# Attention on one core: the value product of a quad in one run, a ring of twelve probability tiles, other places for statistics and normalisation

### What does this kernel compute?

```python
# x: (16, 512, 256), already the layer-normalised input of attention; 16 heads of 16
q = (x @ wq).reshape(B, T, H, D)
lat = x @ w_down
k = (lat @ wk_up).reshape(B, T, H, D)
v = (lat @ wv_up).reshape(B, T, H, D)
q, k = _apply_rope(q, cos, sin), _apply_rope(k, cos, sin)
scores = jnp.einsum('bqhd,bkhd->bhqk', q, k) * scale
pages = jnp.arange(T) // 64
allowed = pages[None, :] <= pages[:, None]
attn = jax.nn.softmax(jnp.where(allowed, scores, finfo.min), axis=-1)
out = jnp.einsum('bhqk,bkhd->bqhd', attn, v).reshape(B, T, E)
return out @ wo
```

### Which lines change?

Before, a quad's PV steps stand apart: A after the quad's own B scores, B after its C scores, C after the next quad's A scores. After, all three stand together, behind the first two A scores of the next quad. The tiles of probabilities grow from ten to twelve, and are taken in turn over quads and batches, since two tiles of the next quad are written while the ten of this one are still to be read. A run's share of the turn is all put behind its C step, so that no other step falls between the three. The statistics and the normalisation of the next input get other places in the turn: statistics at 0.04 to 0.14 instead of 0.30 to 0.43, normalisation at 0.175 to 0.475 instead of 0.595 to 0.715.

```diff
--- before.py
+++ after.py
@@ -849,6 +849,15 @@
 
 GROUPS = "ABC"
 GROUP_BANKS = {"A": 4, "B": 4, "C": 2}
+FIRST_BANK = {"A": 0, "B": 4, "C": 8}
+QUAD_BANKS = 10
+EARLY_BANKS = 2
+PROBS = QUAD_BANKS + EARLY_BANKS
+
+
+def probs_tile(b, g, group, k):
+
+    return (QUAD_BANKS * (QUADS * b + g) + FIRST_BANK[group] + k) % PROBS
 
 
 def score_pieces(group, n):
@@ -877,8 +886,8 @@
            (0.18, ("K", 0)), (0.22, ("SWAP", 1)), (0.29, ("HIGH", 0)), (0.33, ("Q", 1)), (0.365, ("HIGH", 1)),
            (0.39, ("SPLIT", 0)), (0.40, ("K", 1)), (0.415, ("SPLIT", 1)), (0.44, ("SWAP", 2)), (0.51, ("SWAP", 3)),
            (0.61, ("HIGH", 2)), (0.69, ("HIGH", 3)), (0.74, ("SPLIT", 2)), (0.765, ("SPLIT", 3))]
-NEXT_INPUT = [(0.30, ("STATS", 0)), (0.34, ("STATS", 1)), (0.38, ("STATS", 2)), (0.43, ("STATS", 3)),
-              (0.595, ("NORM", 0)), (0.635, ("NORM", 1)), (0.665, ("NORM", 2)), (0.715, ("NORM", 3))]
+NEXT_INPUT = [(0.04, ("STATS", 0)), (0.075, ("STATS", 1)), (0.105, ("STATS", 2)), (0.14, ("STATS", 3)),
+              (0.175, ("NORM", 0)), (0.235, ("NORM", 1)), (0.425, ("NORM", 2)), (0.475, ("NORM", 3))]
 NEXT_STAGE = [(0.20, ("HEAD_STATS",)), (0.40, ("HEAD_NORM", 0)), (0.48, ("HEAD_NORM", 1)), (0.56, ("HEAD_NORM", 2)),
               (0.64, ("HEAD_NORM", 3))]
 VALUES = [(0.02, ("V", 0)), (0.07, ("V", 1))]
@@ -893,30 +902,37 @@
 
     steps = []
     for g in range(first, last):
-        steps += banks_of("S2", g, "A")
+        early = banks_of("S2", g, "A")
+        steps += early[0:EARLY_BANKS]
         if g > first:
-            steps += [("PV", g - 1, "C")]
-        steps += banks_of("S2", g, "B") + [("PV", g, "A")]
+            steps += [("PV", g - 1, x) for x in GROUPS]
+        steps += early[EARLY_BANKS:] + banks_of("S2", g, "B")
         if g > first:
             steps += [("OUT", g - 1)]
-        steps += banks_of("S2", g, "C") + [("PV", g, "B")]
-    return steps + [("PV", last - 1, "C")]
+        steps += banks_of("S2", g, "C")
+    return steps + [("PV", last - 1, x) for x in GROUPS]
 
 
 OUTPUTS = quads_probs(0, QUADS)
-SHARE = {"S1": 6, "S2": 6, "PV": 4, "OUT": 2, "NEG": 0, "MAX": 1}
+SHARE = {"S1": 6, "S2": 6, "OUT": 2, "NEG": 0, "MAX": 1}
+PV_SHARE = {"A": 0, "B": 0, "C": 12}
 
 
 def steps_of(placed):
     return [step for _, step in sorted(placed, key=lambda p: p[0])]
 
 
+def share(step):
+
+    return PV_SHARE[step[2]] if step[0] == "PV" else SHARE[step[0]]
+
+
 def place(main, placed):
 
-    total, done, spread = sum(SHARE[step[0]] for step in main), 0, []
+    total, done, spread = sum(share(step) for step in main), 0, []
     for step in main:
         spread.append((done / total, step))
-        done += SHARE[step[0]]
+        done += share(step)
     return steps_of(spread + list(placed))
 
 
@@ -1103,7 +1119,7 @@
         swapped = [sb(f"swapped{n}", [P, T]) for n in range(2)]
         qk = [sb(f"qk{r}", [P, T]) for r in range(4)]
         parts = [sb(f"parts{r}", [P, 3, T], BF16) for r in range(4)]
-        probs = [sb(f"probs{n}", [P, T]) for n in range(10)]
+        probs = [sb(f"probs{n}", [P, T]) for n in range(PROBS)]
         outT = [sb(f"outT{n}", [P, T]) for n in range(OUT_BANKS)]
         rsum = sb("rsum", [P, NT, 4])
         attn = sb("attn", [P, NT, D])
@@ -1315,7 +1331,7 @@
                         elif kind == "S2":
                             s, used = scores.next()
                             act.wait_ge(score_ready[s], used + 1)
-                            to = probs[{"A": 0, "B": 4, "C": 8}[step[2]] + step[3]]
+                            to = probs[probs_tile(b, *step[1:])]
                             nc.scalar.activation(to[:], p_score[s][:], ACT.Exp, scale=SCALE
                                                  ).then_inc(score_free[s], 1)
                         elif kind == "PV" and step[2] == "C":
@@ -1535,7 +1551,7 @@
                             pe.wait_ge(score_free[freed[step[1:]][0]], freed[step[1:]][1])
                             for piece in range(2 if group == "B" else 1):
                                 for h in range(4):
-                                    k = {"A": h, "B": 4 + h, "C": 8 + h // 2}[group]
+                                    k = probs_tile(b, g, group, h // 2 if group == "C" else h)
                                     of = score_pieces(group, h // 2 if group == "C" else h)
                                     _, back, at, length = of[h % 2 if group == "C" else piece]
                                     t = NT - 1 - back
```

### Where does the old version spend its time?

One profiled execution on the slowest core, in us unless ns is written; L12 is line 12 of the kernel. 1 busy time (PEld: TensorE's weight loads), 2 busy tenths in 40 slices (PEclk: granted clock), 3 DMA queues, 4 the chain that ended last, 5 costly groups with the idle time before them and its releaser, 6 DMA issues. The chain is left out here.

```text
span 1887.7 us, 32027 instructions
## 1 busy us (share of the span) xinstructions
PE 1781.1 (94%) x10554; PEld 1092.8 (58%) x10554; DVE 1311.3 (69%) x3400; ACT 1077.8 (57%) x2260; POOL 844.5 (45%) x923
## 2 busy tenths in 40 slices
PE   6999999999966799999999999999899999999997
PEld 3666666777742355555555555555466666667775
DVE  4777777566648577777777777777277777766664
ACT  4666665125424677777777777777666666621111
POOL 1111111777747665555555555551011111157786
PEclk9999999999978899999999999999999999999999
DMA  2324341999943333333333333332122434259996
GB/s 89 119 86 143 96 132 54 265 256 263 259 87 100 91 102 103 102 102 102 103 102 103 102 102 103 91 91 81 46 87 73 144 96 140 65 161 261 259 267 134
DMA packets 192303, 243.71 MB, mean 129 GB/s; under 512 B 17576, under 2 KB 159624, under 8 KB 192143
## 3 DMA queue, kind: packets, MB, share of 16 engines
q1 hardware_dynamic: 166030, 202.36, 35.5%
q0 software_dynamic: 24576, 37.77, 10.7%
q10 hardware_dynamic: 1536, 1.58, 0.3%
HBM read 126.65 MB, written 63.86 MB: 101 GB/s over the span
## 5 line engine op out<-in xcount | busy, mean ns | idle before, releaser
L1423 DVE TENSOR_REDUCE a_smax<-a_p_ring 128x1 f32<-128x512 f32 (+2 forms) x768 | 355.0, 505 | 132.9 <-PE a_p_ring L1514 127.4
L1319 ACT ACTIVATE a_probs<-a_p_ring 128x512 f32<-128x512 f32 x640 | 368.2, 608 | 106.6 <-PE a_p_ring L1526 105.3
L1514 PE MATMUL a_p_ring<-p_ks,p_qs 100*128 100x512 bf16 (+3 forms) x1024 | 245.2, 305 | 17.4 <-ACT a_smaxT L1356 5.7
L1526 PE MATMUL a_p_ring<-p_qs,p_ks 103*128 103x512 bf16 (+3 forms) x1024 | 243.5, 304 | 7.3 <-ACT a_probs L1319 5.8
L54 POOL TENSOR_TENSOR f_rstd<-f_mv,eps 128x4 f32<-128x4 f32 x31 | 14.4, 463 | 506.0 <-DVE f_mv L48 503.7
L694 ACT ACTIVATE e_silu<-e_p_up 128x176 f32<-128x176 f32 x128 | 40.6, 318 | 311.7 <-PE e_p_up L786 311.7
L533 PE MATMUL f_p_up<-f_xnT,ws1T 128*128 128x512 f32 x384 | 185.5, 605 | 0.1
L574 PE MATMUL f_p_z<-ws2T,f_hidden 128*128 128x256 f32 (+1 forms) x768 | 182.1, 387 | 0.7 <-DVE f_hidden L404 0.7
L533 PE MATMUL f_p_up<-f_xnT,ws3T 128*128 128x512 f32 x384 | 180.4, 592 | 0.0
L141 POOL DMA_INDIRECT h_got<-rows,slot_token x128 | 126.1, 985 | 120.4 <-DVE slot_token L504 81.1
L1542 PE MATMUL a_p_out<-a_probs,p_v 128*32 128x512 f32 (+3 forms) x2048 | 176.6, 445 | 0.4 <-ACT a_probs L1319 0.4
(11 more groups left out here) (173 smaller groups left out, 3541.5 us busy)
## 6 DMA issues: line engine op xcount, KB each, us to landing
h_w<-w_in SPq DMA_DIRECT2D x128, 352.0 KB
p_qs<-a_parts SPq DMA_DIRECT2D x192, 128.0 KB, 2.4
p_ks<-a_parts SPq DMA_DIRECT2D x192, 128.0 KB, 2.4
h_w<-w_in SPq DMA_DIRECT2D x128, 176.0 KB
rows<-first_row SPq DMA_DIRECT2D x16, 640.0 KB, 6.4
rows<-f_row SPq DMA_DIRECT2D x16, 640.0 KB, 6.2
x<-x_in SPq DMA_DIRECT2D x16, 512.0 KB, 5.4
acc<-x SPq DMA_DIRECT2D x16, 512.0 KB, 3.3
```

Of the source, the lines that this page charges most:

```text
L1319: nc.scalar.activation(to[:], p_score[s][:], ACT.Exp, scale=SCALE).then_inc(score_free[s], 1)
L1423: ins = nc.vector.tensor_reduce(smax[:, t, 4 * g + h:4 * g + h + 1], p_score[s][:, at:at + length], AX.X, ALU.max)
L1514: ins = nc.tensor.matmul(p_score[s][:, at:at + length], qs[1 - u][0:SR + MASK, 4 * g + h, t * P:(t + 1) * P], ks[1 - u][0:SR + MASK, 4 * g ...
L1526: ins = nc.tensor.matmul(p_score[s][:, at:at + length], ks[u][0:SR + MASK + TOP, 4 * g + h, t * P:(t + 1) * P], qs[u][0:SR + MASK + TOP, 4 ...
```

### How long did it take before?

| | before |
|---|---|
| median of three runs | 1884.46 us (1883.58 to 1885.12) |
| the profiled execution's own time | 1889.52 us |
| its span in the profile | 1887.7 us |
| mean granted TensorE clock | 0.979 |
| TensorE busy | 1781.1 us, 94% |
| VectorE busy | 1311.3 us, 69% |
| ScalarE busy | 1077.8 us, 57% |
| GpSimd busy | 844.5 us, 45% |

### What was expected?

TensorE was taken to set the pace, busy 46.20 of 47.15 us a batch. 25 us saved, less 10 us for waits, plus 6 us for the quieter last third, gave 21 us: 1863 us, between 1851 and 1880.

### Did it help?

Change in run time: +0.57%.

The changed kernel takes 1897.0 us (median of four runs, 1895.07 to 1900.04) against 1884.02 us before: the ratio is 1.0057, with an interval of 1.0040 to 1.0074. It is slower by 13 us. The profiled execution has a span of 1898.2 us.

What follows compares the result with a forecast made beforehand.

Steps and rivals of the forecast that it cites:

- saving of the joined value product: Value products of a quad joined in one run: 2.40 us instead of 2.84 us a quad, 1.5 us a batch saved.
- the other places: Normalisation leaves the late part of a batch, where scores wait for banks, for earlier stretches: a gain of 6 us.
- give-back of the long run: After each run of value products, banks fill in a burst: some 0.2 us a quad returns as waits, 10 us off.
- the rival: Readers late after every long run cost TensorE 0.7 us in 64 quads, 45 us, ending near 1902 us; slower: chance 0.10.
- the 25: Microseconds saved over 16 batches by joining the value products, from 1.5 us a batch.

### Why was the prediction wrong?

The forecast was 1863 us, faster; the kernel takes 1897.0 us against 1884.02 us before. In what follows, a start of TensorE is late by what it exceeds the regular distance to the start before it (0.22 us behind a score), and the long run is the three value products of a quad, joined.

**The saving of the joined value product was right.** Joining a quad's three value products was to take 2.40 us a quad and save 1.5 us a batch; the run takes 2.38 us, and the batch's value products 9.5 us instead of 11.2 us, some 1.6 us less. With the statistics and normalisations back at their old places, the kernel with the long run was 14 us faster than before (1871.4 us).

**The step that failed was the other places.** They were read as a small gain of 6 us, since they empty the last third of a batch. They are a loss in both kernels: put alone into the kernel before they made it 1896.2 us, slower by 0.49%, and in the changed kernel they cost 25.6 us (1897.0 against 1871.4 us). The expected gain didn't come at all: TensorE's late starts in the last third of a batch add up to 1.7 us before, with the new places alone and in the changed kernel; in the last the bank that comes latest is one of VectorE's (0.63 us late) instead of one of ScalarE's (0.55 us). And the loss at the places where the steps went had no term in the sum. I read what the stretch would lose and didn't read what the steps need at the place they go to.

**The main cause of the slower kernel is the new place of statistics and normalisation, just ahead of the first value run, where both engines that free the score banks are held up.** A batch takes 47.95 us instead of 47.15 us, with two late score starts:

- ScalarE reaches the first normalisation 1.74 us before GpSimd has its scales, and everything behind it waits: the next start of TensorE is 1.09 us late. Moving only that normalisation behind a copy and two exponentials cut the wait to 0.22 us and took this late start away, and the time went from 1897.0 to 1883.1 us. Moving the statistics so that GpSimd came to the scales only after a rotation made the wait 3.24 us, TensorE's late start 2.69 us and the time 1923.9 us; placing the normalisations later again brought it to 1880.7 us.
- VectorE does the last statistics and their aggregation ahead of a shuffle and of the maxima: another start is 0.98 us late. With only the statistics at the new places the kernel took 1884.5 us, with none of them 1871.4 us: 13 us.

The Trainium skill, in "PSUM — Partial Sum Buffer", section "Engine vs sequencer instructions", says that the queues of ScalarE, VectorE and GpSimd are strict first-in, first-out. The trace agrees: no exponential goes past the waiting normalisation in those 1.74 us.

**The same new places cost TensorE three times as much together with the long run.** With the value products apart, ScalarE stood 2.23 us and TensorE lost some 0.7 us in that stretch; two value products of 1.00 us, which need none of the ring's six banks, started just before the stand and at its end. In the changed kernel scores, one projection and the transposes of the maxima fill the stretch, all of them through the six banks, and 2.07 us were lost, 0.98 behind VectorE and 1.09 behind ScalarE. Alone, the long run saved 0.96 us a batch and the new places cost 0.63 us, which would add up to a faster kernel; together they cost 0.80 us a batch. That it is the place of the value products that makes this difference is read from the two timelines and not shown: no run moved one alone, and ScalarE's order differs by one exponential between the two kernels.

**The give-back of the long run had the right size, but not for the reason given; the rival was not the cause.** 10 us were taken off the 25 for readers that are late behind each run (0.2 us in each of 64 quads would have been 13 us). With the old places a batch got 0.96 of some 1.6 us, about 0.6 us less, some 10 us over 16 batches. But in the 4 us behind three of a batch's four runs no start was more than 0.1 us late; the late starts that the kernel before didn't have, 0.20 and 0.29 us a batch, lie ahead of the first and the second run. That the size came out is luck. The rival, that readers starved by the long run cost 0.7 us a quad (45 us against the 25, so some 1904 us and not the 1902 us given), would have kept the kernel slower with the old places too, and it took 1871.4 us. That the measured 1897.0 us lies near the rival's figure doesn't speak for it.

### What carries over to other kernels?

When a step moves in an engine's fixed order, follow its inputs back over all engines to the place where they are ready: here the scales needed 2.1 us from the end of VectorE's aggregation through GpSimd to ScalarE, and the normalisation came sooner, in front of the exponentials that free the bottleneck's banks. And before short pieces of buffer-free work are gathered into one run, look at what they may have covered where they stood: the gathered run is cheaper, but the stretch without them has only the ring between TensorE and a late reader. Time two such edits apart, since the gain of one may lie under the loss of the other.

### What did the runs show of the hardware?

Joining the value products saved 0.09 us for each entry and 0.13 to 0.14 us more for each pair of groups. The Trainium skill, "TensorEngine Tiling (Array Packing)", section "Key Properties", says that a change of tiling mode drains TensorE. The trace agrees in kind: a value product, 32 columns wide, starts 0.31 us after a score, where a score starts after 0.22 us, and the run of three groups costs 2.38 us where three apart cost 2.85 us. It isn't the value product's f32: an f32 projection with all 128 columns starts 0.22 us after a score (909.46 to 909.68 us in the changed kernel).

I had not expected how small a wait of a reader comes through: 1.74 us of ScalarE, in a batch in which it is busy only 35.7 of 48 us, cost 1.09 us of TensorE. Six banks hold two or three scores of either reader, and at 0.22 us a score I estimate that TensorE fills them in 1.3 us.
